# Loading the corner weights in sixteen waited-for pieces, in a two-image convolution and Fourier kernel on eight cores

## The chip, the cores and the metric

The program runs on all 8 cores of one Trainium2 chip, each with two of the sixteen images and with its own copy of the weights. The metric is the device time of the slowest core, in microseconds. Before the change it is 125.73 us, the median of 3 runs (124.75 to 126.67).

## The reference

The input x is 16 x 32 x 96 x 96, float32. Two blocks with a residual each are computed:

```
x = x + L0(gn(x))      # gn: every channel of an image on its own mean and variance
x = x + L1(gn(x))

L0(v):  gate = softmax(mean(v) @ gate_w.T + gate_b)           # 7 experts
        kw1, kb1 = gated sum of the experts' 3x3 kernels and biases, plus shared ones
        out = conv3x3(relu(conv3x3(v, kw1) + kb1), kw2) + kb2  # kernels differ by image
        return v + out
L1(v):  X = v's Fourier modes, 33 x 33 of them                 # two small products with waves
        Y[o,i,j] = sum over c of X[c,i,j] * R[c,o,i,j]         # R complex: the corner weights
        return real(inverse transform of Y)
```

The weights R, folded into sines and cosines, are the "corner weights": two parts (v) of 128 partitions x 17 rows (K1) x 544 float32, the largest input of a core.

## The kernel before, in words

A core holds its two images as 128 partitions (4 row slots of 32 channels) x 24 row groups x 96 columns (`xin`). Every engine has its program written out by hand, in the order in which it is to run, with semaphores between the engines. Names in this text: PE is the matrix engine, DVE the vector engine, ACT the scalar engine, POOL the GpSimd engine, SP the engine that issues all DMA transfers.

**Start.** SP issues the first image in 3 parts, the constants `cst`, the small values `sml` (biases and gate weights), the two expert tensors `wx`, the second image in 3 parts, and then the corner weights `corn` in four groups of rows (KR = 4 rows, the last 5), each as two transfers, with the table of waves `tab` behind the first group (L289 to L300). `const_ld` counts both `cst` and `sml`, so each engine that waits for it waits for both. DVE takes the statistics of the first image (L689), gathers them (`prep_stats`, L691 to L696), and PE adds them up over partitions; DVE computes the norm, from it the gate, and the blended kernels.

**Convolutions.** Each of the four convolutions (two for each image, "stage") goes through 6 phases of 4 row groups. A phase is 9 steps, one for each product of high and low halves and column offset; a step issues two matmuls of the first rows, and two of the last rows of the phase ten steps behind (`convs(a, b)` runs steps a to b of 216, L1100, L1101, L1125, L1126). So phase p begins at step 9p; phases 0 to 5 are the first convolution of image 0, 6 to 11 the second, 12 to 17 and 18 to 23 those of image 1. Five PSUM banks go round. A first convolution's phase is read by ACT (`relu`, which writes the high half of `o` and rewrites the bank) and then by DVE (`o_low`, L788, the low half). A second convolution's phase k reads the halves of phases up to k + 1, so that its phases 4 and 5 (phases 10 and 11 of the whole) both want `o_low(5, ...)`. Its result is added to the image (`add_residual`, L809), followed by statistics (`x2_stats`, L818).

**Kernels.** POOL blends the experts (`gated_kernels`, `blend`), PE spreads a blended kernel over the four slots (`kernel_strips(v, s)`, L1148), ACT copies the high strip (`kernel_high`, L485) and DVE the low one (`kernel_low`, L783). For each part of an image, ACT writes `norm` and the high half of `g` (`normalise`, `g_high`), POOL the low half (`g_low`, L346).

**Second block.** The image after the first block goes to DRAM and comes back in another layout (`store_x2`, `reload_x2`), to be added to the result at the very end. Meanwhile it is normalised again, transposed (L1175), and transformed by columns, rows and picks (L1191, L1224, L1248), with the table of waves. A scale for the mixed modes comes from the sum of squares of all corner weights: ACT squares the last part of `corn` in pieces (`squares(n)`, L544), the first right after the first of its copies of transposed values, and PE takes the rest as products of `corn` with itself (`gram_products`, L1219), between the transforms. Both wait for all corner weights before their first piece. Then come the mixing products (`mixing`, L1257), the inverse transforms (L1311, L1333), and the final sums (L941), stored by SP in six parts.

Of the kernel before, what the change touches and what calls it, by code (L numbers as in the profile page):

```python
# [34 lines left out]
K1 = 17  # L35
# [3 lines left out]
KR = 4  # L39
# [30 lines left out]
def conv_fourier_kernel(nc, x, corners, weights, small, consts, tables, x2_dram, out):  # L70
    with ExitStack() as ctx:
# [3 lines left out]
        def sem(name):  # L75
            return ctx.enter_context(nc.semaphore(name))
# [3 lines left out]
        tab = sb("tab", [P, N16], F16)  # L80
        sml = sb("sml", [P, 2 * EB + 2 * E])
# [133 lines left out]
        t_v = [t_hl[:, t, 0:C * H].rearrange("p (c n) -> p c n", c=C) for t in range(2)]  # L215


        const_ld, tab_ld, weights_ld, zeroed = sem("const_ld"), sem("tab_ld"), [sem("weights_ld0"), sem("weights_ld1")], sem("zeroed")
        x_ld = [[sem(f"x_ld{s}{h}") for h in range(XCH)] for s in range(S)]
        corner_ld = [sem(f"corner_ld{k}") for k in range(4)]  # L220
        out_copy, out_pool = sem("out_copy"), sem("out_pool")

        dve_step, scale_step, blend_step, pool_step = sem("dve_step"), sem("scale_step"), sem("blend_step"), sem("pool_step")
# [59 lines left out]
        @block.sync  # L283
        def _(sp):
            def load_x(s):
                for h in range(XCH):
                    sp.dma_start(xin[:, s, XP[h]:XP[h + 1]], x[s, :, XP[h]:XP[h + 1]]).then_inc(x_ld[s][h], 16)

            load_x(0)  # L289
            sp.dma_start(cst[:], consts).then_inc(const_ld, 16)  # L290
            sp.dma_start(sml[:], small).then_inc(const_ld, 16)
            for v in range(2):
                sp.dma_start(wx[:, v], weights[:, v]).then_inc(weights_ld[v], 16)
            load_x(1)
            for k in range(4):
                a, b = KR * k, KR * k + KR if k < 3 else K1
                for v in range(2):
                    sp.dma_start(corn[:, v, a:b], corners[v, :, a:b]).then_inc(corner_ld[k], 16)
                if k == 0:
                    sp.dma_start(tab[:], tables).then_inc(tab_ld, 16)  # L300

            def store_x2(s, a, b):

                for r in range(R):
                    sp.dma_start(x2_dram[s, R * a + r:R * b:R].rearrange("g c m -> c g m"), xin[C * r:C * r + C, s, a:b]).then_inc(x2_st[s], 16)

            def reload_x2(s):
                for k in range(RELOADS):
                    cols = slice(C * W // RELOADS * k, C * W // RELOADS * (k + 1))
                    sp.dma_start(results[:, s, cols], x2_dram[s].rearrange("n c m -> n (c m)")[:, cols]).then_inc(res_ld[s], 16)  # L310

            sp.wait_ge(x2_done, NCH)
            store_x2(0, 0, G)
            sp.wait_ge(x2_st[0], 16 * R)
            reload_x2(0)
            sp.wait_ge(x2_pool, NPOOL)
            store_x2(1, 0, CG * NPOOL)
            sp.wait_ge(x2_done, S * NCH - NPOOL)
            store_x2(1, CG * NPOOL, G)
            sp.wait_ge(x2_st[1], 2 * 16 * R)  # L320
            reload_x2(1)
            for a, b in OUT:
                store_out(sp, a, b)
            sp.wait_ge(out_st, 16 * len(OUT))

        @block.gpsimd
        def _(pool):
# [18 lines left out]
                nc.gpsimd.tensor_tensor(g[:, 1, a:b, 1:W + 1], norm[:, a:b], g[:, 0, a:b, 1:W + 1], ALU.subtract).then_inc(gl_pool, 1)  # L346

            def gated_biases(s):
                pool.wait_ge(const_ld, 32)
                pool.wait_ge(gate_done, s + 1)  # L350
                nc.gpsimd.tensor_tensor(kbp[:, s], eb, gate[:, s].unsqueeze(1).to_broadcast([P, 2, EB]), ALU.mult).then_inc(kbp_done, 1)

# [47 lines left out]
                                            nrm2[:, s, 0:1], nrm2[:, s, 1:2], ALU.mult, ALU.add).then_inc(xn_pool, 1)  # L400

            pool.wait_ge(zeroed, CLEARED)
            pool.wait_ge(const_ld, 32)
            for n in range(2):
                nc.gpsimd.tensor_copy(ident2[:, P * n:P * n + P], const("ident")).then_inc(ident_done, 1)
            g_low(0, 0)
# [45 lines left out]
        def _(act):  # L452
# [30 lines left out]
            def kernel_high(v, s):  # L483
                act.wait_ge(kw_ps, 2 * (2 * s + v) + 1)
                nc.scalar.copy(kernels[s][v][:, 0].rearrange("p d m -> p (d m)"), strips[0]).then_inc(kw_high, 1)  # L485
# [48 lines left out]

            def squares(n):

                for k in range(4):
                    act.wait_ge(corner_ld[k], 32)
                act.wait_ge(blended, 2 * S - 1)
                a, b = SQUARES[n:n + 2]  # L540
                room = SQ_COLS * (n % SQ_ROOMS)
                if n >= SQ_ROOMS:
                    act.wait_ge(squares_done, n - SQ_ROOMS + 1)
                nc.scalar.activation(u_room[:, room:room + b - a], corn_flat[:, a:b], ACT.Square, accum_out=square_sums[:, n:n + 1]).then_inc(squares_done, 1)  # L544
# [59 lines left out]
            relu(5, 0)  # L604
            g_high(1, 0)
            normalise(1, 1)
            kernel_high(0, 1)
            g_high(1, 1)
            normalise(1, 2)
            g_high(1, 2)  # L610
            residual()
            for k in range(4):
# [44 lines left out]
        def _(dve):  # L657
# [32 lines left out]

            def prep_stats(s):  # L691
                dve.wait_ge(bst_done, 6 * s + 6)
                if s == 0:
                    dve.wait_ge(const_ld, 32)
                step(nc.vector.bn_aggr(stat[:, 1:3], bst[:].rearrange("p a b -> p (a b)")))
                spread(slots, stat, st_rhs)  # L696

            def prep_norm(s, between=None):
                dve.wait_ge(st_sum, s + 1)
                step(nc.vector.bn_aggr(mv[:], st_ps))  # L700
                y, f = rsqrt(mv[:, 1:2], EPS)
                if between:
                    between()
                nc.vector.tensor_scalar(nrm[:, s, 3:4], y, f * GS, None, ALU.mult)
                nc.vector.tensor_scalar(nrm[:, s, 4:5], mv[:, 0:1], -f * GS, y, ALU.mult, ALU.mult).then_inc(nrm_done, 1)  # L705
                nc.vector.tensor_scalar(nrm[:, s, 0:1], y, f, None, ALU.mult)
                step(nc.vector.tensor_scalar(nrm[:, s, 1:2], mv[:, 0:1], -f, y, ALU.mult, ALU.mult))

                step(nc.vector.tensor_scalar(pooled[:], mv[:, 0:1], nrm[:, s, 0:1], nrm[:, s, 1:2], ALU.mult, ALU.add))
                nc.vector.tensor_scalar(gwp[:], gatew, pooled[:], 1.0 / R, ALU.mult, ALU.mult).then_inc(gate_rhs, 1)  # L710
                nc.vector.tensor_scalar(nrm[:, s, 2:3], nrm[:, s, 0:1], 1.0, None, ALU.add)
# [269 lines left out]
            for k in range(3):  # L981
                add_residual(k, 0)
                x2_stats(k, 0)
                if k == 1:
                    o_low(5, 0)
            kernel_low(0, 1)
            for k in range(3, NCH):
# [59 lines left out]
        def _(pe):  # L1047
# [160 lines left out]
            def gram_products(a, b):  # L1208

                if a == 0:  # L1210
                    for k in range(4):
                        pe.wait_ge(corner_ld[k], 32)
                    pe.wait_ge(nrm2_done, 1)
                for k in range(a, b):

# [56 lines left out]
                ins.then_inc(last_done, 1)  # L1272

            def mixing():
                for k in range(4):
                    pe.wait_ge(corner_ld[k], 32)

                pe.wait_ge(u_scalar, 3)
                pe.wait_ge(u_vector, 3)
                bank_products(0, 0)  # L1280
# [56 lines left out]
                    if between and s == 0:  # L1337
                        between()

            pe.wait_ge(const_ld, 32)  # L1340
            stats(0)
            logits(0)
            warm(3, fw[0])
# [10 lines left out]
            convs(28, 50)  # L1354
            logits(1)
            kernel_strips(1, 0)
            convs(50, 96)
            kernel_strips(0, 1)
            convs(96, 132)
            stats2(0)  # L1360
            convs(132, 154)
            kernel_strips(1, 1)
# [151 lines left out]
```

## Time and profile before

| | |
|---|---|
| Median of 3 runs | 125.73 us |
| The profiled execution | 125.7 us |
| Its span, slowest core (6) | 122.7 us |
| Spans of the 8 cores | 121.0 to 122.7 us |
| Busy: PE, DVE, ACT, POOL | 76%, 67%, 56%, 40% of the span |
| Mean granted clock of PE on the cores | 0.975 to 0.987 |
| Moved by DMA | 20.84 MB, mean 170 GB/s |

The profile is that of one execution on its slowest core. The span runs from the first to the last instruction of that core; the execution's own time is 3.0 us longer. Rows of idle time name what ended it: another engine's line, a DMA, or "issue", where the engine waited for nothing that the profile shows.

### The profile page before, as it was taken

What the parts mean: (1) busy time and instruction counts of PE and PEld (TensorE: products, weight loads), DVE (VectorE), ACT (ScalarE), POOL (GpSimd) and SP (SyncE); (2) the same over time, 40 slices, a digit from 0 to 9 for tenths busy, and PEclk for the clock granted to TensorE, in tenths of its full rate; (3) what the DMA queues carried; (4) which work ended last, traced back from release to release, by engine and by line L of the source; (5) the groups of instructions that cost most, each with busy time, mean ns of one, the idle gap of its engine ahead of it and who ended that gap; (6) DMA issues with size and microseconds to landing.
All of it is one profiled execution on the core that took longest, in us unless ns stands there. A gap on an engine that the chain in (4) does not pass through costs nothing.

```text
span 122.7 us, 4948 instructions; the slowest of 8 cores (121.0 to 122.7 us)
## 1 busy us (share of the span) xinstructions
PE 93.3 (76%) x2140; PEld 71.6 (58%) x2140; DVE 82.6 (67%) x226; ACT 68.3 (56%) x125; POOL 49.7 (40%) x70
## 2 busy tenths in 40 slices
PE   0001199999795792999999999999989987998510
PEld 0001114688584571877866668999878873876400
DVE  1335998958953584559436399996888598696550
ACT  4000397247699068078687869899990332535410
POOL 3001052998578519944923434553022032003630
PEclk9999999999999999999999999999999999999985
DMA  3899999999999970087277049258200000007766
GB/s 92 225 238 291 306 355 324 325 307 337 312 358 315 330 273 20 19 205 172 69 126 205 0 107 236 50 145 195 55 0 5 5 5 0 5 5 198 217 186 175
DMA packets 13284, 20.84 MB, mean 170 GB/s; under 512 B 7120, under 2 KB 11088, under 8 KB 12240
## 3 DMA queue, kind: packets, MB, share of 16 engines
q1 hardware_dynamic: 13264, 20.54, 57.4%
q8 instruction: 16, 0.26, 1.0%
q14 instruction: 4, 0.03, 0.1%
HBM read 15.82 MB, written 4.72 MB: 167 GB/s over the span
## 4 chain that ended last, share of the span: by engine, by line
PE 55%; DVE 20%; issue 9%; DMA 6%; ACT 4%; SPq 1%; DVEq 1%; ACTq 0%
PE bank L1100 15%; DMA sml<-in_small 6%; PE bank L1311 5%; PE bank L1125 5%; PE bank L1126 5%; PE bank L1175 4%; PE bank L1191 4%; PE bank L1333 4%; PE bank L1053 3%; DVE norm L915 3%; PE bank L1257 2%; DVE bst L818 2%; PE bank L1148 2%; DVE xin L809 2%; PE bank L1248 2%
## 5 line engine op out<-in xcount | busy, mean ns | idle before, releaser
L1100 PE MATMUL bank<-g,kernel 64*64 64x384 f16 x108 | 19.1, 326 | 2.2 <-issue 2.2
L1126 PE MATMUL bank<-o,kernel 64*64 64x384 f16 x108 | 19.7, 325 | 1.3 <-issue 1.3
L1100 PE MATMUL bank<-o,kernel 64*64 64x384 f16 x108 | 19.6, 325 | 0.8 <-DVE o L788 0.8
L1125 PE MATMUL bank<-o,kernel 64*64 64x384 f16 x108 | 19.9, 326 | 0.0
L1101 PE MATMUL bank<-o,kernel 64*64 64x384 f16 x108 | 19.6, 325 | 0.0
L1126 PE MATMUL bank<-g,kernel 64*64 64x384 f16 (+2 forms) x108 | 19.5, 325 | 0.0
L1125 PE MATMUL bank<-g,kernel 64*64 64x384 f16 x108 | 19.1, 326 | 0.0
L1101 PE MATMUL bank<-g,kernel 64*64 64x384 f16 x108 | 19.1, 327 | 0.0
L346 POOL TENSOR_TENSOR g<-norm,g 128x576 f16<-128x576 f32 (+1 forms) x7 | 9.7, 1392 | 12.2 <-ACT g L466 9.0
L493 ACT ACTIVATE o<-bank,kb,wsc 128x384 f16<-128x384 f32 (+1 forms) x14 | 8.7, 636 | 10.5 <-PE bank L1126 10.4
L1100 PEld LDWEIGHTS bank<-o,kernel 64*64 64x64 f16 x108 | 10.6, 106 | 5.6 <-issue 2.6
L459 ACT ACTIVATE norm<-xin,nrm 128x576 f32<-128x576 f32 (+1 forms) x7 | 6.5, 924 | 11.9 <-DVE nrm L705 11.9
L1101 PEld LDWEIGHTS bank<-g,kernel 64*64 64x64 f16 x108 | 11.1, 107 | 2.4 <-issue 2.4
L1100 PEld LDWEIGHTS bank<-g,kernel 64*64 64x64 f16 x108 | 11.1, 107 | 2.3 <-ACT kernel L485 0.5
L1125 PEld LDWEIGHTS bank<-o,kernel 64*64 64x64 f16 x108 | 10.5, 106 | 1.2 <-issue 0.2
L1126 PEld LDWEIGHTS bank<-o,kernel 64*64 64x64 f16 x108 | 10.7, 106 | 0.5
L1125 PEld LDWEIGHTS bank<-g,kernel 64*64 64x64 f16 x108 | 10.4, 106 | 0.9
L788 DVE TENSOR_TENSOR o<-bank,o 128x384 f16<-128x384 f32 (+1 forms) x14 | 6.9, 511 | 5.5 <-ACT bank L496 5.4
L1101 PEld LDWEIGHTS bank<-o,kernel 64*64 64x64 f16 x108 | 10.6, 105 | 0.0
L1126 PEld LDWEIGHTS bank<-g,kernel 64*64 64x64 f16 x108 | 10.4, 106 | 0.1
L845 DVE TENSOR_TENSOR t_hl<-bank,t_hl 96x512 f16<-96x512 f32 x12 | 7.8, 681 | 3.7 <-ACT t_hl L515 3.7
L809 DVE SCALAR_TENSOR_TENSOR xin<-bank,wsc,xin 128x384 f32<-128x384 f32 x8 | 4.9, 616 | 7.3 <-PE bank L1126 7.3
(161 smaller groups left out, 283.2 us busy)
## 6 DMA issues: line engine op xcount, KB each, us to landing
corn<-in_corners SPq DMA_DIRECT2D x6, 1088.0 KB, 21.6
corn<-in_corners SPq DMA_DIRECT2D x2, 1360.0 KB, 33.3
xin<-in_x SPq DMA_DIRECT2D x6, 384.0 KB, 8.9
results<-x_scratch SPq DMA_DIRECT2D x16, 144.0 KB, 3.7
x_scratch<-xin SPq DMA_DIRECT2D x4, 288.0 KB, 5.2
out<-results SPq DMA_DIRECT2D x2, 576.0 KB, 4.3
out<-results SPq DMA_DIRECT2D x4, 288.0 KB, 3.3
wx<-in_weights SPq DMA_DIRECT2D x2, 384.0 KB, 8.8
```

What stands on the lines that cost most here:

```text
L346: nc.gpsimd.tensor_tensor(g[:, 1, a:b, 1:W + 1], norm[:, a:b], g[:, 0, a:b, 1:W + 1], ALU.subtract).then_inc(gl_pool, 1)
L459: nc.scalar.activation(norm[:, a:b].rearrange("p g m -> p (g m)"), xin[:, s, a:b].rearrange("p g m -> p (g m)"), ACT.Identity, bias=nrm[:, ...
L493: nc.scalar.activation(dst[:, 0], ps, ACT.Relu, bias=kb[0:rows, s:s + 1], scale=ps_sc[0:rows, 0:1])
L788: ins = nc.vector.tensor_tensor(dst[:, 1], ps, dst[:, 0], ALU.subtract)
L809: nc.vector.scalar_tensor_tensor(out=dst, in0=conv_bank(2 * s + 1, k)[:, 0:CG * W], scalar=ps_sc[:, 1:2], in1=dst, op0=ALU.mult, op1=ALU.a ...
L845: nc.vector.tensor_tensor(t_v[1][:, :, cols], t_banks[s][k][0:W, :].rearrange("p (n c) -> p c n", c=C), t_v[0][:, :, cols], ALU.subtract). ...
L1100: nc.tensor.matmul(ps[0:64, 0:n_cols], left[0][rows], left[1], start=(n == 0), stop=False)
L1101: ins = nc.tensor.matmul(ps[64:128, 0:n_cols], right[0][rows], right[1], start=(n == 0), stop=False)
L1125: nc.tensor.matmul(ps[64:128, 0:CG * W], right[0][rows], right[1], start=False, stop=last)
L1126: ins = nc.tensor.matmul(ps[0:64, c0:c1], left[0][rows], left[1], start=False, stop=last)
L1175: ins = nc.tensor.transpose(t_banks[s][k][0:W, P * q:P * q + P], norm[:, TG * k + q, :], const("ident"))
L1311: ins = nc.tensor.matmul(zr_ps[k % 3][at:at + LP, S * H * o:S * H * (o + 1)], waves[:, 4 * k + 2 * o + q], rhs[:, l], start=(n == 0 and o ...
```

## The change

SP waits before it issues a corner transfer until the transfer two ahead of it has landed; there are 16 transfers of two rows (the last two of three) with a semaphore each, the two parts in turn, and the table of waves comes behind them all. `sml` has a semaphore of its own, `small_ld`. POOL and DVE wait for it where they first read `sml`, and DVE gathers its statistics ahead of the wait for `cst`. DVE does `o_low(5, 0)` after the first added residual of image 0 instead of the second. ACT does `kernel_high(0, 1)` two items later, and PE the strips that it reads (`kernel_strips(0, 1)`) five steps later. The second wait for the corner weights, ahead of the mixing, is gone, and ACT waits for them only at its first piece of squares.

```diff
-        corner_ld = [sem(f"corner_ld{k}") for k in range(4)]
+        NLOADS, CORNERS_AHEAD = 16, 2
+        corner_ld = [sem(f"corner_ld{n}") for n in range(NLOADS)]
...
-            sp.dma_start(sml[:], small).then_inc(const_ld, 16)
+            sp.dma_start(sml[:], small).then_inc(small_ld, 16)
...
-            for k in range(4):
-                a, b = KR * k, KR * k + KR if k < 3 else K1
-                for v in range(2):
-                    sp.dma_start(corn[:, v, a:b], corners[v, :, a:b]).then_inc(corner_ld[k], 16)
-                if k == 0:
-                    sp.dma_start(tab[:], tables).then_inc(tab_ld, 16)
+            for n in range(NLOADS):
+                v, k = n % 2, n // 2
+                if n >= CORNERS_AHEAD:
+                    sp.wait_ge(corner_ld[n - CORNERS_AHEAD], 16)
+                a, b = 2 * k, 2 * k + 2 if n < NLOADS - 2 else K1
+                sp.dma_start(corn[:, v, a:b], corners[v, :, a:b]).then_inc(corner_ld[n], 16)
+            sp.dma_start(tab[:], tables).then_inc(tab_ld, 16)
...
             def gated_biases(s):
-                pool.wait_ge(const_ld, 32)
+                pool.wait_ge(small_ld, 16)
...
             def squares(n):
-                for k in range(4):
-                    act.wait_ge(corner_ld[k], 32)
+                if n == 0:
+                    for ld in corner_ld:
+                        act.wait_ge(ld, 16)
...
             normalise(1, 1)
-            kernel_high(0, 1)
             g_high(1, 1)
             normalise(1, 2)
+            kernel_high(0, 1)
             g_high(1, 2)
...
             def prep_stats(s):
                 dve.wait_ge(bst_done, 6 * s + 6)
+                step(nc.vector.bn_aggr(stat[:, 1:3], bst[:].rearrange("p a b -> p (a b)")))
                 if s == 0:
-                    dve.wait_ge(const_ld, 32)
-                step(nc.vector.bn_aggr(stat[:, 1:3], bst[:].rearrange("p a b -> p (a b)")))
+                    dve.wait_ge(const_ld, 16)
                 spread(slots, stat, st_rhs)
...
                 step(nc.vector.tensor_scalar(nrm[:, s, 1:2], mv[:, 0:1], -f, y, ALU.mult, ALU.mult))
+                if s == 0:
+                    dve.wait_ge(small_ld, 16)
                 step(nc.vector.tensor_scalar(pooled[:], mv[:, 0:1], nrm[:, s, 0:1], nrm[:, s, 1:2], ALU.mult, ALU.add))
...
                 x2_stats(k, 0)
-                if k == 1:
+                if k == 0:
                     o_low(5, 0)
...
             def mixing():
-                for k in range(4):
-                    pe.wait_ge(corner_ld[k], 32)
...
-            pe.wait_ge(const_ld, 32)
+            pe.wait_ge(const_ld, 16)
...
-            convs(50, 96)
+            convs(50, 101)
             kernel_strips(0, 1)
-            convs(96, 132)
+            convs(101, 132)
```

## Rows read from the trace of the kernel before

**Rows 1.** The page: busy time, DMA share in 40 slices, the chain by engine.

```profile
PE 93.3 (76%) x2140; PEld 71.6 (58%) x2140; DVE 82.6 (67%) x226; ACT 68.3 (56%) x125; POOL 49.7 (40%) x70
...
DMA  3899999999999970087277049258200000007766
...
PE 55%; DVE 20%; issue 9%; DMA 6%; ACT 4%; SPq 1%; DVEq 1%; ACTq 0%
```

**Rows 2.** The page: a DMA queue's packets, MB, share of 16 engines.

```profile
q8 instruction: 16, 0.26, 1.0%
```

**Rows 3.** Waits of PE: us in total, times, longest us.

```profile
PE bank L1333 <- issue: 1.2, 1, 1.2
PE bank L1100 <- DVE o L788: 0.8, 1, 0.8
```

**Rows 4.** Chain of waits, 36 to 50 us: start us, us, what.

```profile
38.62 1.26 issue
...
42.45 0.32 PE bank L1100
...
46.56 2.19 issue
```

**Rows 5.** Windows: length, busy (instructions) of each engine, PEclk, DMA share, GB/s.

```profile
22.00:38.60 16.60, 15.89 (x319) 12.04 (x317) 12.41 (x39) 10.92 (x21) 13.37 (x18) 1.00 0.99 327
38.60:49.00 10.40, 6.17 (x134) 4.48 (x136) 5.95 (x12) 5.76 (x7) 5.97 (x7) 1.00 0.64 224
49.00:62.00 13.00, 13.00 (x292) 10.31 (x284) 7.74 (x22) 7.68 (x14) 8.80 (x13) 1.00 0.49 117
```

**Rows 6.** Waits of PE on core 3, 36 to 50 us.

```profile
PE bank L1126 <- issue: 2.3, 1, 2.3
```

**Rows 7.** Windows of core 0, columns as in rows 5.

```profile
38.60:41.20 2.60, 0.06 (x1) 0.00 (x0) 0.14 (x1) 1.21 (x2) 2.37 (x4) 0.94 0.96 339
41.20:44.00 2.80, 2.71 (x36) 2.59 (x36) 1.77 (x4) 0.00 (x0) 0.33 (x1) 0.50 0.97 334
```

**Rows 8.** Timeline of SP's queue: start us, us, line, operation, count.

```profile
2.13 0.43 SPq L290 DMA_DIRECT2D cst<-in_consts  x1
2.61 0.48 SPq L291 DMA_DIRECT2D sml<-in_small  x1
...
8.79 6.56 SPq L298 DMA_DIRECT2D corn<-in_corners  x6
51.02 3.42 SPq L305 DMA_DIRECT2D x_scratch<-xin  x4
```

**Rows 9.** DMA issues: count, KB each, median us from issue to landing.

```profile
xin<-in_x SPq DMA_DIRECT2D x6, 384.0 KB, 8.9
...
out<-results SPq DMA_DIRECT2D x2, 576.0 KB, 4.3
...
tab<-in_tables SPq DMA_DIRECT2D x1, 609.0 KB, 17.3
cst<-in_consts SPq DMA_DIRECT2D x1, 200.5 KB, 6.6
sml<-in_small SPq DMA_DIRECT2D x1, 15.0 KB, 7.8
```

**Rows 10.** Timeline of DVE: start, us, operation, count [idle before, releaser].

```profile
10.50 0.32 DVE L695 BATCH_NORM_AGGREGATE stat<-bst 128x2 f32<-128x36 f32 x1 [0.44 <-DMA sml<-in_small]
...
40.48 0.62 DVE L809 SCALAR_TENSOR_TENSOR xin<-bank,wsc,xin 128x384 f32<-128x384 f32 x1 [1.78 <-PE bank L1126]
```

**Rows 11.** Timeline of ACT: its first piece of squares.

```profile
63.89 0.74 ACT L544 ACTIVATE u<-corn 128x640 f32<-128x640 f32 x1
```

**Rows 12.** Timeline of ACT around the strips of the second image.

```profile
36.96 0.93 ACT L496 ACTIVATE bank<-bank,kb,wsc 128x384 f32<-128x384 f32 x2
...
43.94 0.48 ACT L485 CAST kernel<-bank 128x384 f16<-128x384 f32 x1 [4.17 <-PE bank L1148]
```

**Rows 13.** Timeline of POOL: the last low part of g.

```profile
47.26 1.59 POOL L346 TENSOR_TENSOR g<-norm,g 128x768 f16<-128x768 f32 x1 [0.24 <-ACT g L466]
```

More of the change, by code:

```diff
@@ L215, in conv_fourier_kernel @@
         t_v = [t_hl[:, t, 0:C * H].rearrange("p (c n) -> p c n", c=C) for t in range(2)]
-        const_ld, tab_ld, weights_ld, zeroed = sem("const_ld"), sem("tab_ld"), [sem("weights_ld0"), sem("weights_ld1")], sem("zeroed")
+        const_ld, small_ld, tab_ld, weights_ld, zeroed = sem("const_ld"), sem("small_ld"), sem("tab_ld"), [sem("weights_ld0"), sem("weights_ld1")], sem("zeroed")
         x_ld = [[sem(f"x_ld{s}{h}") for h in range(XCH)] for s in range(S)]
-        corner_ld = [sem(f"corner_ld{k}") for k in range(4)]
+        NLOADS, CORNERS_AHEAD = 16, 2
+        corner_ld = [sem(f"corner_ld{n}") for n in range(NLOADS)]
         out_copy, out_pool = sem("out_copy"), sem("out_pool")
@@ L402, in _ @@
             pool.wait_ge(zeroed, CLEARED)
-            pool.wait_ge(const_ld, 32)
+            pool.wait_ge(const_ld, 16)
             for n in range(2):
@@ L1210, in gram_products @@
                 if a == 0:
-                    for k in range(4):
-                        pe.wait_ge(corner_ld[k], 32)
+                    for ld in corner_ld:
+                        pe.wait_ge(ld, 16)
                     pe.wait_ge(nrm2_done, 1)
@@ L1274, in mixing @@
             def mixing():
-                for k in range(4):
-                    pe.wait_ge(corner_ld[k], 32)
                 pe.wait_ge(u_scalar, 3)
```

## The prediction

> **What bounds the kernel now.** I read the page first: TensorE (PE) is busy 76% of a 122.7 us span, and the chain of waits is 55% PE, 20% VectorE (DVE) and 9% "issue", time in which an engine waited for nothing that the profile shows [rows 1]. In the slices of 3.07 us, the DMA engines stand at 9 from the third to the fourteenth, then at 7, and 0 follows: the loads, corner weights last, end at about 46 [rows 1]. Then I asked what PE waits for once the convolutions run: 0.8 us for the low output at L788 and 1.2 us of "issue" at L1333 [rows 3], and two more "issue" waits that the chain between 36 and 50 us puts in place. PE stops at 38.62 for 1.26 us in the middle of a phase, goes on at 42.45 after the wait for DVE, and stops at 46.56 for 2.19 us [rows 4]. The windows show what is special there: 6.17 us busy of 10.40 from 38.6 to 49, but 13.00 of 13.00 from 49 to 62, when the corner weights are in [rows 5]. The first stop is on other cores too: 2.3 us on core 3 [rows 6], and on core 0 PE is busy 0.06 us of 2.60 [rows 7]. After this stop core 0 also ran at half clock: granted clock 0.50 (1.2 GHz) from 41.2 to 44, with 36 matmuls in 2.8 us, where core 6 has 292 in 13 us, 63 in 2.8, at 1.00 [rows 5, 7].
>
> What is a stop without a waiter? Queue 8, "instruction", moved 0.26 MB in 16 packets, 16 KB each, and PE has 2 x 2140 instructions [rows 1, 2]: a packet for every 267. The window that holds both stops has 134 + 136 = 270 instructions [rows 5]. So I read both stops as PE at the end of a block of instructions whose successor comes late, behind the corner weights, all of which SP has issued by 15.4 us (8.79 + 6.56) [rows 8]. Between 49 and 62 a block of that size goes through in about 6 us without a stop (292 + 284 instructions in 13 us) [rows 5].
>
> **The change, part by part.** All terms are against the profiled run, 125.7 us for a span of 122.7 (3.0 around it); the median of the runs shown is 125.73, so nothing is to be converted.
>
> *Small values on their own semaphore.* DVE started L695 at 10.50, held 0.44 us by the 15 KB transfer [rows 10], which landed at 10.41 (2.61 + 7.8); the constants landed at 8.7 (2.13 + 6.6) [rows 8, 9]. What follows is a chain of DVE and PE. **-0.4 us.** The new wait of DVE for the small values stands behind the first normalisation, and they land before L695 starts today: nothing. PE and POOL wait for less than before.
>
> *Corner weights, two under way.* 16 transfers for 8, so 8 more issues on SP, which does nothing else from 15.4 to 51.02 [rows 8]. What goes is the queue: at most two transfers of 128 x 4352 bytes, 1.11 MB, are ahead of an instruction packet, 3.4 us at the 327 GB/s of that stretch [rows 5], where now it is up to all 9.47 MB. The stops cost 1.26 + 2.19 = 3.45 us on this core [rows 4], 2.6 plus the slow clock on core 0 [rows 7]. Nearest rows for what is left: zero, as between 49 and 62, and all of it, as between 38.6 and 49. I stay near the first, since a block lasts 6 us and only part of 3.4 us is added to a delivery that fits into 6 us without traffic, and leave 0.5 us. **-2.9 us** (bounds 0 and -3.45, and one new stop of up to 1.2 us if the transfers now reach into the blocks after 46 us).
>
> The Trainium skill (DMA: Bandwidth & Descriptors, Rules for kernel authors) asks for at least 1 MiB per DMA for full bandwidth, which speaks against pieces of 0.56 MB; no row here times a corner piece by itself. By its fit in the same page (Anatomy of one DMA), 2.0 us + bytes / 436e3, a piece would take 3.3 us as an estimate, and the load would end sooner than before.
>
> My own price for a piece is that of the 576 KB output transfer, 4.3 us from issue to landing [rows 9]. With two under way, 1.11 MB go per 4.3 us, or 259 GB/s for 327 before; 17 rows of weights are 8.5 such pairs. The stream starts at about 16: 47, less 9.47 MB and 0.62 MB of tables at 327 GB/s [rows 1, 5, 9]. End: 16 + 8.5 x 4.3 = 52.5 us. The first user is ScalarE (ACT) at 63.89 [rows 11], which moves to about 59.8: 7 us to spare, so the later landing costs nothing. The tables follow in the same queue, and the transforms that read them start after 70 us. SP issues its last corner piece when the third last has landed, about 48 us; the store of x2, which could move from 51.02 [rows 8] to 47, comes 1 us late behind it. That store and its reload have until the final sums of the last 20 us: nothing.
>
> *o_low(5, 0) ahead of the second residual.* It frees the rows for phase 10. ACT has written its bank at 37.89 (36.96 + 0.93) [rows 12], DVE is idle for the 1.78 us ahead of 40.48 [rows 10], and does it only after L809 and L818 of the next group; PE stands 0.8 us for it [rows 3]. Done in that gap it is ready before PE asks. **-0.8 us.** Nothing is queued behind it in that gap.
>
> *ACT's kernel_high(0, 1) two items later, PE's strips five steps later.* ACT stands 4.17 us ahead of L485 with two parts of the second image's g queued behind it [rows 12]; now the first of them runs in that gap, from 39.8, the second from about 43.0, and POOL's low parts, of which the last started at 47.26 [rows 13], end by 45.7. Without this, a faster PE would meet them near 47: it is the cover for the other gains, worth nothing alone. Price of the delay: steps of four matmuls come 0.18 us apart (13 us for 292) [rows 5], so the strips come 0.9 us later, at about 42.2 with the stops gone. ACT is free by 41.6, its copy runs from about 42.5 for 0.48, and phase 12 begins at about 43.8: 0.7 us to spare. DVE's kernel_low waits before the fourth residual for some 0.5 us; that bank is asked for four phases on. Taking away the corner waits in front of the mixing costs nothing, those waits had long been met.
>
> Sum: -0.4 - 2.9 - 0.8 = -4.1 us. **Forecast 121.6 us.** From 50 us on the work keeps its order, and PE, with no idle time between 49 and 62 [rows 5], hands the gain on; the stop of 1.2 us at L1333 near the end [rows 3] stays.
>
> **Rivals.**
> 1. *The stops stay.* They could be the delivery of the block itself, whatever lies in the corner queue. For it: there is one more near the end, 1.2 us at L1333, with output stores of only 0.58 MB and less about [rows 3, 9]. Against: none between 49 and 62. Gain then 0.4 + 0.8: **124.5 us**. The Trainium skill (DMA: Bandwidth & Descriptors, Queues, rings and completion order) says that each engine goes round robin between queues, packet by packet, so that the depth of one queue would not hold up another; by that rule this rival is right. The first stop under full traffic on three cores, and 13 us without one as soon as it ends, speak against it in this trace.
> 2. *The pieces come too slowly (the other side).* Squares on ACT wait for all 16, with the second image's copies queued behind them and PE's transposes behind these. By the sum above, the load is in time up to 59.8, a round of 5.15 us per pair; the gain is used up at 63.9, a round of 5.6 us; from 5.9 us on the kernel is slower by over 2%. For it: loads of 384 KB in the first queue took 8.9 us, though with others ahead of them [rows 9]. Against: 4.3 us for 576 KB. At 6.6 us, halfway between these two rows, the end is 72.1, 12.3 us late, less 4.1: **133.9 us**.
> 3. *A new stop.* The stream now runs until 50, so it covers one more block end, with the x2 stores and the tables behind it. If this costs 1.2 us and one old stop stays with 1.2: **123.5 us**.
>
> **How the numbers follow.** Forecast 0.67, its own range 120.5 to 123.0; rival 1 0.14, rival 3 0.12, rival 2 0.07. The lower end is all of 3.45 with the rest as summed, 121.0, less 0.6 of the 1 us by which the runs shown lie to either side of their median, 120.4 (a core that has the slow clock as well gains more, but is not the slowest); the upper end takes in rival 3 and the near side of rival 1, 124.3. A measurement of this kernel tells about 2%, 2.5 us, from no change: under 123.2 is faster. That is the forecast and part of rival 3: 0.73; within 2%: 0.21; slower: 0.06.
>
> **What would show it.** L695 without a wait for the small values. No "issue" wait over 0.5 us on PE between 30 and 60 us on any core (rival 1: two remain; rival 3: one after 46). No wait for L788 near phase 10. DMA slices below 9 from 14 to 50 us, at about 260 GB/s. ACT's first square without a wait for a DMA (rival 2: it has one, and the transposes behind it stop). I am wrong if PE's stops keep their length with half-empty DMA engines, or if the conv phase gets shorter but PE stands for ACT or POOL around phase 12.

## The result, and the profile after

The changed kernel takes 120.62 us, the median of 4 runs (119.91 to 121.44); the kernel before, in 4 runs beside it, 125.40. The ratio is 0.967, with a 95% interval from 0.961 to 0.973, which is 4.1 us less by the ratio and 4.8 us by the two medians. The profiled run took 120.28 us for a span of 117.8 on its slowest core, core 7; before it was 125.7 for 122.7 on core 6. All comparisons below leave out, on both sides, runs in a second, slower state; e1, e10 and e11 below, which lost five or six of their ten runs to it and were profiled in it, are the least certain.

The page of the changed kernel, with busy time, DMA share by slice, the chain by engine, and the DMA issues (count, KB each, median us from issue to landing):

```profile
span 117.8 us, 4953 instructions; the slowest of 8 cores (115.5 to 117.8 us)
...
PE 93.5 (79%) x2140; PEld 72.3 (61%) x2140; DVE 82.5 (70%) x226; ACT 68.5 (58%) x125; POOL 49.6 (42%) x70
...
DMA  2999983887678688789994589628300000006776
...
q8 instruction: 16, 0.26, 1.0%
...
PE 62%; DVE 16%; DMA 6%; issue 6%; ACT 4%; POOLq 1%; POOL 1%; SPq 1%; DVEq 0%; ACTq 0%
...
corn<-in_corners SPq DMA_DIRECT2D x14, 544.0 KB, 4.8
...
corn<-in_corners SPq DMA_DIRECT2D x2, 816.0 KB, 7.3
```

PE does the same work, 93.5 us for 93.3 [rows 1], in a span 4.9 us shorter. "issue" has fallen from 9% to 6% of the chain. The DMA digits, which stood at 9 up to the fourteenth slice and at 0 in the sixteenth and seventeenth, about 46 to 52 us [rows 1], now lie mostly at 6 to 8 from the sixth on, with 8 and 7 where the 0 were. The bytes of queue 8 are the same as before [rows 2].

The windows of core 7 for the same stretches as [rows 5] (length, busy time and instructions of each engine, granted clock, DMA share, GB/s):

```profile
22.00:38.60 16.60, 16.06 (x329) 12.38 (x329) 11.80 (x40) 11.15 (x20) 13.17 (x19) 1.00 0.78 221
38.60:49.00 10.40, 10.14 (x234) 8.22 (x229) 8.25 (x17) 6.16 (x9) 8.64 (x9) 1.00 0.79 223
49.00:62.00 13.00, 13.00 (x269) 9.48 (x259) 7.67 (x21) 10.50 (x21) 7.46 (x11) 1.00 0.92 265
```

In the second window PE was busy 6.17 of 10.40 us before; now it is busy 10.14, with 234 matmuls for 134. The corner weights, which had ended there, now come at 221 to 265 GB/s through all three windows.

Waits of PE on core 7 (us in total, times, longest us):

```profile
PE bank L1335 <- issue: 1.6, 2, 1.2
...
PE bank L1131 <- issue: 0.3, 1, 0.3
```

The stops of 1.26 and 2.19 us in the convolutions [rows 4] have left 0.3 us. The wait of 0.8 us for the low output [rows 3] is not in the list any more. The stop near the end (L1333 before, L1335 now) stays at 1.2 us.

Where the gain builds up can be read from one instruction that is there six times, the added residual of image 0 on DVE. First the kernel before on core 6, then the changed one on core 7, both by their line's own view (durations, first and last start) and by rows of the timeline:

```profile
L809 DVE SCALAR_TENSOR_TENSOR xin<-bank,wsc,xin x6: 616/618/620, 37.5 to 50.4; 128x384 f32<-128x384 f32 x6
...
42.92 0.62 DVE L809 SCALAR_TENSOR_TENSOR xin<-bank,wsc,xin 128x384 f32<-128x384 f32 x1 [0.62 <-PE bank L1126]
```

```profile
L814 DVE SCALAR_TENSOR_TENSOR xin<-bank,wsc,xin x6: 600/617/619, 36.6 to 45.3; 128x384 f32<-128x384 f32 x6
...
37.72 0.69 DVE L793 TENSOR_TENSOR o<-bank,o 128x384 f16<-128x384 f32 x2
38.64 0.62 DVE L814 SCALAR_TENSOR_TENSOR xin<-bank,wsc,xin 128x384 f32<-128x384 f32 x1 [0.23 <-PE bank L1131]
...
40.12 0.62 DVE L814 SCALAR_TENSOR_TENSOR xin<-bank,wsc,xin 128x384 f32<-128x384 f32 x1 [0.26 <-PE bank L1131]
```

The first residual starts 0.9 us earlier (36.6 for 37.5). The second is 1.8 us earlier (38.64 for 40.48 [rows 10]): the first stop lies between, 0.3 us for 1.26. The third is 2.8 us earlier (40.12 for 42.92): the low output, now started at 37.72 instead of after the second residual, is what lies between. The last is 5.1 us earlier, and the second stop, 2.19 us, lies ahead of it. After that the lead is handed on: ACT's first squares start at 59.03 for 63.89 [rows 11], 4.9 us earlier, and the span ends 4.9 us earlier.

### The profile page after: what moved, and what is told of

It is laid out like the page before. It is cut to its first block, busy times and chain, and to the rows that moved or that the text cites. A ratio compares the mean times of both kernels' runs of the same rounds, so it can differ in the third digit from the quotient of the medians.

```text
span 117.5 us, 4953 instructions; the slowest of 8 cores (115.5 to 117.8 us)
## 1 busy us (share of the span) xinstructions
PE 92.3 (79%) x2140; PEld 72.0 (61%) x2140; DVE 83.1 (71%) x226; ACT 68.4 (58%) x125; POOL 49.4 (42%) x70
## 4 chain that ended last, share of the span: by engine, by line
PE 60%; DVE 17%; DMA 6%; issue 6%; ACT 4%; POOLq 1%; POOL 1%; SPq 1%; DVEq 0%; ACTq 0%
PE bank L1105 13%; PE bank L1262 6%; DMA xin<-in_x 6%; PE bank L1130 6%; PE bank L1313 5%; PE bank L1131 5%; PE bank L1180 4%; PE bank L1058 4%; PE bank L1196 4%; PE bank L1335 3%; DVE bst L823 2%; DVE u L872 2%; DVE xin L814 2%; PE bank L1253 2%; PE bank L1224 1%
## 5 line engine op out<-in xcount | busy, mean ns | idle before, releaser
L1130 PE MATMUL bank<-o,kernel 64*64 64x384 f16 x108 | 19.3, 326 | 0.0
L1106 PE MATMUL bank<-o,kernel 64*64 64x384 f16 x108 | 19.3, 325 | 0.0
L1105 PE MATMUL bank<-o,kernel 64*64 64x384 f16 x108 | 19.2, 325 | 0.0
L1131 PE MATMUL bank<-o,kernel 64*64 64x384 f16 x108 | 19.2, 325 | 0.0
L1130 PE MATMUL bank<-g,kernel 64*64 64x384 f16 x108 | 19.1, 326 | 0.0
L1105 PE MATMUL bank<-g,kernel 64*64 64x384 f16 x108 | 18.8, 325 | 0.1
L1106 PE MATMUL bank<-g,kernel 64*64 64x384 f16 x108 | 18.8, 325 | 0.0
L1262 PE MATMUL bank<-corn,u 128*32 128x128 f32 x272 | 8.6, 274 | 1.4 <-issue 0.9
## 6 DMA issues: line engine op xcount, KB each, us to landing
results<-x_scratch SPq DMA_DIRECT2D x16, 144.0 KB, 3.7
```

Of the source, the lines that this page charges most:

```text
L1105: nc.tensor.matmul(ps[0:64, 0:n_cols], left[0][rows], left[1], start=(n == 0), stop=False)
L1106: ins = nc.tensor.matmul(ps[64:128, 0:n_cols], right[0][rows], right[1], start=(n == 0), stop=False)
L1130: nc.tensor.matmul(ps[64:128, 0:CG * W], right[0][rows], right[1], start=False, stop=last)
L1131: ins = nc.tensor.matmul(ps[0:64, c0:c1], left[0][rows], left[1], start=False, stop=last)
L1262: ins = nc.tensor.matmul(mix_ps[a][C * k:C * k + C, at:at + P], u[:, v, l, KR * k:KR * k + KR].rearrange("p k q -> p (k q)"), corn[:, v, K ...
```

## The experiments

The theory: PE's stops come from a block of its instructions that is late behind the bytes of corner weights already handed to the DMA engines; fewer bytes under way and the stops go. Rival 1 says that the stops do not depend on that queue's depth. The "stops" in the following table are the "issue" waits of PE in its list of waits, added over the 8 cores of one profiled run, those that lie in 34 to 50 us and in 50 to 62 us. "Under way" is what SP lets be in flight of the corner weights at once.

| Kernel | Corner bytes under way | Ratio to before, interval | Stops, us |
|---|---|---|---|
| before | 9.47 MB | 1 | 24.5 / 0 |
| changed | 1.1 MB | 0.967 [0.961, 0.973] | 1.0 / 1.0 |
| changed, once more | 1.1 MB | 0.968 [0.964, 0.972] | 1.0 / 0 |
| e2, 16 under way | 9.47 MB | 0.994 [0.989, 1.000] | 22.6 / 0 |
| e4, 4 under way | 2.2 MB | 0.987 [0.977, 0.997] | 20.1 / 0 |
| e11, 2 of double size | 2.2 MB | 0.994 [0.988, 1.000] | 24.2 / 1.6 |
| e5, 1 under way | 0.56 MB | 1.146 [1.138, 1.153] | 0 / 0 |
| e1, loading alone | 1.1 MB | 0.993 [0.986, 0.999] | 9.2 / 5.3 |
| e3, all but the loading | 9.47 MB | 0.996 [0.990, 1.003] | 27.2 / 0 |
| e7, strips back | 1.1 MB | 0.970 [0.963, 0.976] | 1.7 / 2.9 |
| e8, small values back | 1.1 MB | 0.974 [0.967, 0.981] | 2.3 / 0.6 |
| e10, low output back | 1.1 MB | 0.981 [0.976, 0.986] | 2.7 / 5.5 |
| e9, two under way in the tail too | 1.1 MB | 0.965 [0.959, 0.970] | 0 / 0 |
| e12, e9 with low output back | 1.1 MB | 0.981 [0.975, 0.987] | 2.9 / 2.2 |

### Is it the depth of the queue?

**All 16 pieces at once.** The changed kernel, whose SP waits for no corner piece:

```diff
-        NLOADS, CORNERS_AHEAD = 16, 2
+        NLOADS, CORNERS_AHEAD = 16, 16
```

> The changed kernel with CORNERS_AHEAD = 16: the same 16 pieces, none waited for. If the depth of the queue in bytes, or in transfers, is what delays the blocks: the two stops are back at 1 to 2.6 us each, ratio to before 0.985 to 0.992. If it is the size of the piece that counts (an instruction packet waits for so many descriptors ahead of it, which are half as long here): the stops are half as long or gone, ratio 0.970 to 0.980. If the depth does not matter at all: ratio 0.967 as the changed kernel.

Measured: 0.994, 3.4 us more than the changed kernel by the two ratios (0.027 x 125.4). Both stops are back on all eight cores, 1.0 to 1.8 us each. The waits of PE on core 2, 34 to 62 us:

```profile
PE bank L1131 <- issue: 1.8, 1, 1.8
PE bank L1105 <- issue: 1.7, 1, 1.7
```

Pieces, bytes and everything else on the engines are those of the changed kernel; only the number under way differs. So what SP lets be under way makes the stops, and rival 1 falls.

**Four under way.**

```diff
-        NLOADS, CORNERS_AHEAD = 16, 2
+        NLOADS, CORNERS_AHEAD = 16, 4
```

> The changed kernel with four pieces under way in place of two (2.2 MB, 6.8 us at 327 GB/s). If the delay of a block grows with what is queued: stops of 0.5 to 1.5 us come back in part, ratio to before 0.972 to 0.982, corner weights landed by about 50 us. If two under way only helps because the DMA engines now and then run dry, four is as bad as all: ratio 0.985 to 0.992. If neither: 0.967.

Measured: 0.987, and stops of 20.1 us in all, nearly those of a queue without a limit; core 1 has the same two waits, 1.8 and 1.7 us. A piece takes 7.4 us to land (7.0 to 7.6 by core). The effect is no slope over the bytes under way: most of it is there at 2.2 MB, and it is nearly gone at 1.1 MB. The ratio falls to the branch of the expectation in which two under way help because the DMA engines then run dry now and again; more on this below.

**Eight transfers of double size, two under way.** This has as many transfers under way as the changed kernel and as many bytes as the run with four:

```diff
-        NLOADS, CORNERS_AHEAD = 16, 2
+        NLOADS, CORNERS_AHEAD = 8, 2
...
-                a, b = 2 * k, 2 * k + 2 if n < NLOADS - 2 else K1
+                a, b = KR * k, KR * k + KR if n < NLOADS - 2 else K1
```

> The changed kernel with 8 pieces of four rows (1.11 MB each) and two under way, so the bytes under way are those of four pieces of two rows. If the bytes (or the time that they take) delay the blocks: stops as with four pieces, 1 to 2 us at both places on most cores, ratio to before 0.978 to 0.985. If the number of transfers does: as the changed kernel, 0.967 to 0.970.

Measured: 0.994, and stops of 24.2 us. The waits of PE on core 0, 34 to 62 us:

```profile
PE bank L1105 <- issue: 3.6, 1, 3.6
PE bank L1131 <- issue: 0.3, 1, 0.3
```

Two transfers under way are not enough to keep the stops away; the bytes in them count as well. A transfer of 1088 KB lands after 8.3 us, so the stream runs at 2.23 MB / 8.3 us = 268 GB/s, where pieces of 544 KB run at 1.11 MB / 4.8 us = 232. The larger pieces are the better way to load and the worse kernel.

**One under way.**

```diff
-        NLOADS, CORNERS_AHEAD = 16, 2
+        NLOADS, CORNERS_AHEAD = 16, 1
```

> The changed kernel with one piece under way. A piece alone takes 3.3 to 4.3 us, 16 of them 53 to 69 us: the weights land at 69 to 85 us, and ScalarE's squares, due at 59, wait 10 to 26 us for them; ratio to before 1.05 to 1.18 (the rival of my prediction that ends on the other side). PE's stops at the first places: gone on all cores, if the depth makes them; 0.5 to 1 us on some cores, if a single piece is enough to be late behind.

Measured: 144.0 us, a ratio of 1.146. No core has a stop between 34 and 62 us. Core 1, SP's queue, ACT's first squares, and a window (columns as above):

```profile
6.80 69.50 SPq L301 DMA_DIRECT2D corn<-in_corners  x16
```

```profile
82.84 0.74 ACT L547 ACTIVATE u<-corn 128x640 f32<-128x640 f32 x1 [25.60 <-DMA corn<-in_corners]
```

```profile
55.00:84.00 29.00, 6.78 (x123) 4.02 (x120) 1.88 (x4) 3.03 (x7) 0.99 (x1) 0.68 0.54 167
```

This is the prediction's rival 2, the pieces that come too slowly, made real: ACT stands 25.6 us for the last corner weights, and PE does 6.8 us of work in 29. The granted clock there is 0.68 on average, between the two levels of 1.2 GHz (0.50) and 2.4 GHz (1.00). A piece by itself takes 3.9 us to land.

**When the instruction packets come.** The traces also hold the time of every DMA packet, those of queue 8 included. In the fourteen profiles, each "issue" stop of PE of 0.25 us or more between 34 and 62 us comes after 699, 955, 1212, 1467 or 1724 of its matmuls and weight loads, so at places 255 to 257 instructions apart, and PE goes on 1.0 to 1.6 us after a packet of queue 8 has landed. On core 6 of the kernel before, two such packets ran from 37.67 to 38.63 and from 46.53 to 47.47, and PE went on at 39.88 and 48.76. So the stops stand at the ends of blocks of one packet's size and end with a packet's landing, as the theory has it.

A packet takes about 1 us in every kernel (medians 0.96 to 1.07); what differs is when it starts. From the instruction after the 699th to the start of the next packet it is 4.3 to 6.7 us over the cores of the kernel before, 4.8 to 5.7 with all but the loading changed (e3), 4.5 to 5.0 with sixteen under way (e2), 3.7 to 5.5 with four (e4), 3.5 to 7.0 with two of double size (e11), but 0.4 to 3.9 in the changed kernel and 0.1 to 1.0 with one under way (e5, on seven cores). With the low output moved PE needs 5.4 us for this block (6.4 with the wait for it), so a packet that starts more than some 3 us in is late (an estimate: 5.4 less 1.0 for the packet and 1.3 until PE goes on). The start comes hardly later with 9.47 MB under way than with 2.2.

The runs do not tell the bytes under way apart from DMA engines that are never idle. From 22 to 38 us the DMA share, as a mean of the cores, was 1.01 before, 0.99 (e2), 0.97 (e4) and 0.95 (e11), all with stops, and 0.78 in the changed kernel and 0.49 in e5. No run holds one of the two and moves the other. The share alone is not the rule either: e1 below has 0.77 and stops of 9.2 us, and the changed kernel has 0.93 from 50 to 62 us and stops of 1.0.

### What is each part worth?

**The loading alone**, on the kernel before (semaphores, sixteen pieces, the waits of ACT and PE for them):

```diff
-            for k in range(4):
-                a, b = KR * k, KR * k + KR if k < 3 else K1
...
+            for n in range(NLOADS):
+                v, k = n % 2, n // 2
+                if n >= CORNERS_AHEAD:
+                    sp.wait_ge(corner_ld[n - CORNERS_AHEAD], 16)
...
```

> The kernel before with the new corner loading alone (16 pieces, two under way, table behind them); small values and all orders as before. My theory (PE's two 'issue' stops are late instruction blocks behind the deep corner queue): both stops fall to under 0.5 us each on every core, the wait of PE for o_low at L788 (0.8 us) and DVE's wait for the small values (0.44 us on core 6) stay; 2.5 to 3.4 us faster, ratio 0.973 to 0.980. If the stops belong to the blocks themselves and the gain of the change came from the order: ratio 0.995 to 1.005. If the orders are needed as cover for a faster PE: gain only 1 to 2 us, ratio 0.985 to 0.992, with new waits of PE for ACT or POOL near phases 12 to 14.

Measured: 0.993, 0.9 us less than before (0.1 to 1.7), where 2.5 to 3.4 were expected. The stops have shrunk, from 3.1 us for a core on average to 1.8 (14.5 / 8), but not gone: in the profiled run cores 0 and 2 have none of them and spans of 117.1 and 117.4 us, as short as the changed kernel's, and core 3 of the same die, 124.7 us long, has these waits from 34 to 62 us:

```profile
PE bank L1104 <- issue: 3.2, 1, 3.2
PE bank L1129 <- issue: 1.5, 1, 1.5
PE bank L1103 <- DVE o L791: 0.8, 1, 0.8
```

The time is that of the slowest core. Over this kernel's runs the median core takes 118.2 us for 120.3 before, but the slowest core 121.4 for 121.9: the median core gains 2.1 us and the slowest 0.5.

**All but the loading**, the changed kernel with the old eight transfers:

```diff
-            for n in range(NLOADS):
-                v, k = n % 2, n // 2
-                if n >= CORNERS_AHEAD:
-                    sp.wait_ge(corner_ld[n - CORNERS_AHEAD], 16)
...
+            for k in range(4):
+                a, b = KR * k, KR * k + KR if k < 3 else K1
...
```

> The changed kernel with the old corner loading (8 transfers, all issued at once, table behind the first two); small values, o_low and strips as changed. By my sum it gains 0.4 + 0.8 = 1.2 us: ratio 0.988 to 0.993, stops of 1 to 2.6 us remain at the two places, and no wait for o_low. If the orders carry the change: ratio near 0.970.

Measured: 0.996, 0.5 us less than before, an interval that holds zero; 1.2 were expected. Every core has both stops, 27.2 us in all for 24.5. The first is shorter than before (12.7 us over the cores for 16.8), but the second is longer, 14.5 us for 7.7 or 0.85 us for each core: the wait of 0.8 us for the low output, which lay in the block between them, is gone, and PE waits about as much longer for the next block. While the block is late, moving the low output earlier gains next to nothing.

So the parts do not add up: 0.9 and 0.5 us alone, 4.1 together.

**The low output back in its place**, all else as changed:

```diff
-                if k == 0:
+                if k == 1:
                     o_low(5, 0)
```

> The changed kernel with o_low(5, 0) back behind the second residual. By my sum PE waits 0.8 us for it again before phase 10 and the kernel is 0.8 us slower, ratio to the changed kernel 1.005 to 1.008. If the wait is hidden by a late block that is due at the same time: 1.000, with a shorter stop. If it changes where PE meets the end of a block: 1.010 and more.

Measured: 0.981, so it is worth 1.7 us on top of the rest (0.0137 x 125.3; 0.9 to 2.5 by the two intervals), twice what was expected. The waits of PE on core 6, 34 to 62 us:

```profile
PE bank L1106 <- issue: 2.8, 2, 2.2
PE bank L1105 <- DVE o L793: 0.8, 1, 0.8
PE bank L1105 <- issue: 0.4, 1, 0.4
```

The 0.8 us are as expected, and on every core. The other part is "issue" again: 8.2 us over the eight cores for 1.0 in the changed kernel beside it, 0.9 us for each. 0.8 + 0.9 = 1.7, though this adds a mean over the cores of one run, not the slowest core's time. The median core says much the same: 118.1 us for 116.7, 1.4 more.

**Why do the stops come back?** They lie mostly after 50 us, where the last corner pieces, the table and the four stores of the image are in flight together. If those were the reason, the low output's surplus would go once that tail is held to two under way as well:

```diff
+            sp.wait_ge(corner_ld[NLOADS - 2], 16)
             sp.dma_start(tab[:], tables).then_inc(tab_ld, 16)
...
+                    if s == 0 and r == 0:
+                        sp.wait_ge(corner_ld[NLOADS - 1], 16)
+                    elif s == 0 and r == 1:
+                        sp.wait_ge(tab_ld, 16)
+                    elif s == 0:
+                        sp.wait_ge(x2_piece[r - 2], 16)
...
```

Here `x2_piece[r]` is a new semaphore that tells of the landing of store r of image 0.

> The changed kernel with the rule of two under way kept to the end: the table of waves waits for the last corner piece but one, the four stores of x2 of image 0 for the last piece, the table, and each for the store two ahead. In the changed kernel's profiles some cores stop for 0.9 to 1.6 us near 54 us, three block ends later. If this is an instruction block behind the tail of the corner weights, the table and the stores: no stop there, the slowest core 0.5 to 1 us shorter, ratio to before 0.960 to 0.966. If the stop has another cause: 0.967 to 0.970. If the stores' delay reaches the end: slower than the changed kernel.

Measured: 0.965. There is no stop on any core between 34 and 62 us, the 0.3 to 0.6 us of the changed kernel included. In time it cannot be told from the changed kernel.

The same with the low output back:

> The kernel with o_low(5, 0) back (3.4 us slower than the changed one at the median, 0.8 by my sum), with the rule of two under way kept to the end as in the run beside it. If what o_low's place costs beyond its own wait is that PE then asks for its block behind the stores of x2 instead of ahead of them (stops of up to 2.6 us near 57 us): ratio to before 0.968 to 0.975, within 1.3 us of the run beside it. If it is the stops at the first two places on single cores: 0.980 to 0.990.

Measured: 0.981, 2.0 us more than without the move back (0.016 x 125.8). The tail is held to two, and stops are there all the same, on five cores, 5.1 us in all or 0.6 for each. Core 1, 34 to 62 us:

```profile
PE bank L1114 <- issue: 1.4, 1, 1.4
PE bank L1114 <- DVE o L802: 0.8, 1, 0.8
PE bank L1140 <- issue: 0.6, 1, 0.6
```

So the tail as the reason of the price falls, though the stops are fewer in this profile (5.1 us for 8.2). That the low output in its old place goes with stops of 0.6 to 0.9 us for a core was measured twice. The packets show it as well: after the 699th instruction the next one starts up to 5.9 and 5.8 us later in these two profiles, and in that of e1 up to 6.1, but at most 4.0 us later in the five with two under way and the low output moved. Why this is so stays open. None of the runs tells whether it is PE's place in its block at the time of the request, or something else.

**The strips and the high kernel back**, so that `kernel_high(0, 1)` stands ahead of `g_high(1, 1)`, and

```diff
-            convs(50, 101)
+            convs(50, 96)
             kernel_strips(0, 1)
-            convs(101, 132)
+            convs(96, 132)
```

> The changed kernel with kernel_high(0, 1) and PE's strips back in their old places. My theory (cover for a faster PE): PE waits for ACT or POOL near phases 12 to 16, 0 to 1 us; ratio to the changed kernel 1.000 to 1.008. If the strips' place is what lets the loading work (the wait of PE and ACT at the strips falls on a block boundary): stops of 1 us or more return, ratio to the changed kernel 1.012 to 1.025. If nothing: 1.000.

Measured: 0.970, 120.65 us for 120.73 beside it. This part of the change has no effect on the time that these runs could show.

**The small values back on the constants' semaphore:**

```diff
-            sp.dma_start(sml[:], small).then_inc(small_ld, 16)
+            sp.dma_start(sml[:], small).then_inc(const_ld, 16)
...
             def prep_stats(s):
                 dve.wait_ge(bst_done, 6 * s + 6)
+                if s == 0:
+                    dve.wait_ge(const_ld, 32)
                 step(nc.vector.bn_aggr(stat[:, 1:3], bst[:].rearrange("p a b -> p (a b)")))
...
```

> The changed kernel with cst and sml on one semaphore and DVE waiting for both ahead of its first gathering, as before. By my sum 0.4 us slower on the slowest core (0 to 1.1 us by core), ratio to the changed kernel 1.002 to 1.009. If the transfers of the start are no longer late for another reason: 1.000.

Measured: 0.974, 121.22 us for 120.73. The 0.5 us are within what the intervals leave open. The wait itself is back on seven of eight cores, with 0.17 to 0.79 us; DVE on core 4:

```profile
9.96 0.32 DVE L698 BATCH_NORM_AGGREGATE stat<-bst 128x2 f32<-128x36 f32 x1 [0.79 <-DMA sml<-in_small]
```

## Why the prediction came out as it did, by its own steps

**The reading of the stops** was right. "PE at the end of a block of instructions whose successor comes late, behind the corner weights" had been worked out from a packet for every 267 instructions [rows 1, 2] and 270 in the window with both stops [rows 5]; the places of the stops, 255 to 257 instructions apart, and the packets that land 1.0 to 1.6 us ahead of their ends bear it out. One number, that of the transfers under way, brings the stops back and takes them away. Rival 1 fell with it. The Trainium skill (DMA: Bandwidth & Descriptors, Queues, rings and completion order) has the engines go round robin between queues, packet by packet. The prediction took from this that the depth of one queue would not hold up another. Then sixteen under way would have run like two, and the measurement, 3.4 us between them, decides against that reading for this kernel. Between four and sixteen under way the stops do differ little (20.1 and 22.6 us).

**Small values, -0.4.** DVE starts L696 at 9.69 without a wait, 0.8 us earlier than before; 0.3 us of that is the image, which came so much earlier on this core (6.88 for 7.20). Undoing the part costs 0.5 us by the medians. The term holds as far as it can be told.

```profile
9.69 0.32 DVE L696 BATCH_NORM_AGGREGATE stat<-bst 128x2 f32<-128x36 f32 x1
```

**Corner weights, -2.9.** 0.5 us were left for stops; 0.3 are left on the profiled core, and 0 to 0.8 on the others. For the profiled core the term is right. Taken from the changed kernel it is worth 3.4 us (e2) to 3.7 (all but the loading). What failed is that it could be had by itself: alone it gave 0.9. The sum was made on one core, and the other cores, on which the delivery of a block is late by other amounts, set the time.

**The low output, -0.8.** The wait was sized rightly, 0.8 us; the term was not. It is worth 1.7 to 2.0 us, since stops come back on single cores with it. The prediction had costed the terms as if a wait for DVE and a stop for instructions had nothing to do with each other. This is the term that was mis-sized, and it pushes the forecast up: 121.6 was said, 120.62 measured.

**The sum** came near partly by luck. The prediction's terms of 0.4, 2.9 and 0.8 add up to 4.1 us. Taken alone, the loading is worth 0.9 us and all the rest 0.5; taken out of the whole, small values, loading and low output are worth 0.5, 3.4 and 1.7, 5.6 in all for 4.1 to 4.8 measured. Parts that depend on each other have no price of their own that could be added up.

**The piece's price, 4.3 us.** It measured 4.8 us for the first fourteen (4.8 to 5.4 by core) and 7.3 for the last two, of 816 KB. By itself a piece takes 3.9 us (e5). The fit of the Trainium skill (DMA: Bandwidth & Descriptors, Anatomy of one DMA) gave an estimate of 3.3 us, less than any corner piece measured here (the shortest took 3.5, in e5); that fit is stated for transfers that GpSimd issues, and these are issued by SP. SP on core 7, in its queue's timeline:

```profile
6.81 44.10 SPq L301 DMA_DIRECT2D corn<-in_corners  x16
50.96 0.43 SPq L302 DMA_DIRECT2D tab<-in_tables  x1
51.43 9.59 SPq L307 DMA_DIRECT2D x_scratch<-xin  x4
```

The last corner piece is issued at 50.6 instead of about 48 and lands after up to 7.3 us, so the weights are in by 57.9 instead of 52.5. The first reader, on core 7 and on core 4:

```profile
59.03 0.74 ACT L547 ACTIVATE u<-corn 128x640 f32<-128x640 f32 x1
```

```profile
59.35 0.74 ACT L547 ACTIVATE u<-corn 128x640 f32<-128x640 f32 x1 [1.64 <-DMA corn<-in_corners]
```

On core 7 it has no wait, but of the 7 us to spare only 1.1 are left. On core 4 ACT waits 1.64 us for the weights and on core 5 0.62, so "7 us to spare" was wrong on these two cores: the round was 4.8 us on core 7, just under the 5.15 up to which the load was said to be in time, and 5.4 on core 4, over it. It cost no time here, as these cores' spans, 117.0 and 116.2 us, are shorter than the slowest one's 117.8. So rival 2 came in small, nearer than its chance of 0.07 said, and with one piece under way it came in full.

**The x2 store** does run later, from 51.43 and for 9.59 us where it was 51.02 and 3.42 [rows 8], since SP and the tail of the load are in its way. Nobody waits for it: the prediction's reason, that its reader is in the last 20 us, holds.

**Order of the high kernel and the strips, 0.** It measured nothing. The stronger claim, that without it "a faster PE would meet" POOL's low parts near 47 us, fell: with the old order and the stops gone the time is the same (e7).

**What would show it.** L695 without a wait, no wait for the low output, DMA slices below 9: as said. The rate was 221 and 223 GB/s up to 49 us, not the 260 that were said, and ACT's first square waited on two cores. "No issue wait over 0.5 us on any core" was missed by a little. Core 0 of the changed kernel has one of 0.6 us near 54 us, and in the second profile core 5 has one of 1.0 near 37. The first is rival 3, the new stop, in small, the second what is left of an old one. They come on single cores, and a kernel without any (e9) takes no less time that these runs could show.

The end stop of 1.2 us stays, as said. The result lies within the range, 120.4 to 124.3, and near its lower end, as the low output's term would have it.

## What to carry to other kernels

When a long program of unrolled matmuls stops for nothing that the trace names, count instructions between the stops and set them against the packets of the instruction queue; then see what bulk load is under way and cap its bytes. Here 1.1 MB held, with the low output moved, where 2.2 MB did not. The cap has another side, the reader of the load: work out the round of the queue up to which the load is still in time, and measure both sides of it. With a metric that is the slowest of eight cores, read the waits on all eight, and test parts both alone and taken out of the whole, since a stop that is left on any one core hides what the others have gained.

## What was not expected of the hardware

- The effect of the bytes under way is steep: from 34 to 50 us, over eight cores, 0 us of stops with 0.56 MB, 1.0 in both profiles of the changed kernel with 1.1 MB, 20.1 with 2.2 MB, 22.6 with 9.47 MB. With 1.1 MB and the rest as before (e1) it was 9.2.
- With the same program on eight cores, the stops differ by core and run: 0 on two cores and 4.7 us on a third in one execution (e1).
- A stop ahead of PE is not a fixed price. When a wait of 0.8 us inside a block went away, the stop at the block's end grew by 0.85 us for each core (e3).
- PE's unexplained stops came 255 to 257 of its instructions apart, and ended 1.0 to 1.6 us after a 16 KB packet of the instruction queue had landed, in every profile that had them.
- Two transfers of 1088 KB under way moved 268 GB/s, two of 544 KB 232 GB/s, and one of 544 KB about 143 (557 KB in 3.9 us): the cap that takes the stops away costs bandwidth.
